# Closing layer normalisation and store moved from a stage of their own into the grouped-query attention stage

## The edit

The closing stage is gone. In the grouped-query stage, while a batch is worked on, the batch before is normalised in place in x: VectorE aggregates the statistics of both tiles and adds epsilon in slot 20, subtracts the mean and multiplies by the scale in slots 21 and 22; GpSimd takes the root as a power of -0.5 in slot 22, multiplies the tiles by it in slots 23 and 24 and adds the bias in slots 25 and 26; the sync engine's queue stores the two tiles at the end of its step. The last batch is finished behind the loop, tile by tile, with both large operations on VectorE. Scale and bias are loaded with the other constants at the start of the stage.

```diff
-def attention_stage(..., enc, heads, kv_heads, first_stage=False):
+def attention_stage(..., enc, heads, kv_heads, first_stage=False, final=None):
...
+    N_CONST = (7 if small else 4) + (2 if final else 0)
+    FINAL_SLOT = out_slots[3] + 5
...
     @block.sync
+        if final:
+            small_in += [(f_scale[:, :], row_of(final[0], D)), (f_bias[:, :], row_of(final[1], D))]
+        def store(t, b):
+            passed(sp, s.f_normed, at(b, TOK, t + 1), s.sp_passed)
+            n = at(b, TOK, t)
...
+                sp.dma_start(rows[bass.ds(n, 1)].rearrange("a p d -> p a d"), x[:, bass.ds(n, 1), :]).then_inc(s.stored, 16)
...
             for u in order:
                 stack(u, p)
+            if final and finish:
+                for t in range(TOK):
+                    store(t, prv(b))
...
     @block.gpsimd
+        def inverse_root(start, end, n):
+            pool.wait_ge(s.f_var_in, n)
+            nc.gpsimd.tensor_tensor(f_rstd[:, start:end], f_var[:, start:end], exponent[:, start:end],
+                                    ALU.pow).then_inc(s.f_rstd_in, 1)
+        def final_part(part, t, b):
+            n = at(b, TOK, t)
+            tile = x[:, n:n + 1, :] if isinstance(n, int) else x[:, bass.ds(n, 1), :]
+            if part == 0:
+                passed(pool, s.f_centred, at(b, TOK, t + 1), s.pool_passed)
+                nc.gpsimd.tensor_tensor(tile, tile, f_rstd[:, t:t + 1].rearrange("p (a d) -> p a d", a=1)
+                                        .broadcast_to([P, 1, D]), ALU.mult).then_inc(s.f_scaled, 1)
+            else:
+                passed(pool, s.f_scaled, at(b, TOK, t + 1), s.pool_passed)
+                nc.gpsimd.tensor_tensor(tile, tile, f_bias[:, :].rearrange("p (a d) -> p a d", a=1),
+                                        ALU.add).then_inc(s.f_normed, 1)
         def step(b, attend, project, finish):
             for t in range(NU if attend else SUM_LAG):
+                if final and attend and finish and t >= FINAL_SLOT:
+                    k = t - FINAL_SLOT
+                    if k == 0:
+                        inverse_root(0, TOK, at(prv(b), 1, 1))
+                        pool.wait_ge(s.f_rstd_in, at(prv(b), 1, 1))
+                    elif k <= 2 * TOK:
+                        final_part((k - 1) // TOK, (k - 1) % TOK, prv(b))
                 for u, ub in unit_at(t, SUM_LAG, b, attend, finish):
                     pool.wait_ge(s.inv_done, at(ub, NU, u + 1))
...
     @block.vector
+        def final_moments(start, end, b):
+            for t in range(start, end):
+                dve.wait_ge(s.f_stats_in, at(b, TOK, t + 1))
+                dve.sem_inc(s.dve_passed, 1)
+                nc.vector.bn_aggr(f_moments[:, t, :], f_stats[:, t, :]).then_inc(s.f_moments_in, 1)
+            dve.wait_ge(s.f_moments_in, at(b, TOK, end))
+            nc.vector.tensor_scalar(f_var[:, start:end], f_moments[:, start:end, 1], final[2], None,
+                                    ALU.add).then_inc(s.f_var_in, 1)
+        def centre(t, b):
+            tile = x_tile(at(b, TOK, t))
+            nc.vector.scalar_tensor_tensor(out=tile, in0=tile, scalar=f_moments[:, t, 0:1],
+                                           in1=f_scale[:, :].rearrange("p (a d) -> p a d", a=1),
+                                           op0=ALU.subtract, op1=ALU.mult).then_inc(s.f_centred, 1)
...
+                    if final and FINAL_SLOT - 1 <= t < FINAL_SLOT + TOK - 1:
+                        centre(t - FINAL_SLOT + 1, prv(b))
+                    if final and t == FINAL_SLOT - 2:
+                        final_moments(0, TOK, prv(b))
...
+            if not attend and final:
+                for t in range(TOK):
+                    add_out(t, prv(b))
+                    take_stats(t, prv(b))
+                    final_moments(t, t + 1, prv(b))
+                    if t > 0:
+                        last_tile(t - 1, prv(b))
+                last_tile(TOK - 1, prv(b))
...
-def last_norm(nc, ctx, shared, gamma, beta, out):
...
-                            enc=a["ctx_2048"], heads=32, kv_heads=8)
-        with stage_of(nc) as stage:
-            last_norm(nc, stage, shared, L1["gamma"], L1["beta"], out)
+                            enc=a["ctx_2048"], heads=32, kv_heads=8, final=(L1["gamma"], L1["beta"], 1e-6))
```

More of the change, by code:

```diff
@@ L141, in attention_stage @@
 def attention_stage(nc, ctx, name, shared, out, *, q_src, weights, biases, norm, mask, mask_kind,
-                    enc, heads, kv_heads, first_stage=False):
+                    enc, heads, kv_heads, first_stage=False, final=None):
     x, mean, rstd, stats, ident, banks = (shared[n] for n in ("x", "mean", "rstd", "stats", "ident", "banks"))
@@ L201, in attention_stage @@
         n_scale, n_bias = sb("n_scale", [P, D]), sb("n_bias", [P, D])
+    if final:
+        f_scale, f_bias, exponent = sb("f_scale", [P, D]), sb("f_bias", [P, D]), sb("exponent", [P, TOK])
+        f_stats, f_moments = sb("f_stats", [P, TOK, 6]), sb("f_moments", [P, TOK, 2])
+        f_var, f_rstd = sb("f_var", [P, TOK]), sb("f_rstd", [P, TOK])
     score_bank, pt_bank = banks[0:2], banks[2:4]
@@ L217, in attention_stage @@
         turned pt_even pt_odd pv_done ctx_high ctx_split out_done x_biased out_added stats_done
-        stack_zero sp_passed dve_passed""", w_in=w_in, enc_loaded=enc_loaded, stacked=stacked)
+        stack_zero sp_passed dve_passed pool_passed
+        exponent_in f_stats_in f_moments_in f_var_in f_rstd_in f_centred f_scaled f_normed stored""", w_in=w_in, enc_loaded=enc_loaded, stacked=stacked)
     if small:
@@ L253, in attention_stage @@
     N_DMA = {"q": 3, "k": 6 if small else 3}
-    N_CONST = 7 if small else 4
+    N_CONST = (7 if small else 4) + (2 if final else 0)
+    FINAL_SLOT = out_slots[3] + 5
     def in_slot(t, slot, b, attend, finish):
@@ L326, in _ @@
                 sp.dma_start(dst[:, :], row_of(src, D)).then_inc(s.norm_in, 16)
+        if final:
+            small_in += [(f_scale[:, :], row_of(final[0], D)), (f_bias[:, :], row_of(final[1], D))]
+        def store(t, b):
+            passed(sp, s.f_normed, at(b, TOK, t + 1), s.sp_passed)
+            n = at(b, TOK, t)
+            rows = out.rearrange("b (t p) d -> (b t) p d", p=P)
+            if isinstance(n, int):
+                sp.dma_start(rows[n], x[:, n, :]).then_inc(s.stored, 16)
+            else:
+                sp.dma_start(rows[bass.ds(n, 1)].rearrange("a p d -> p a d"), x[:, bass.ds(n, 1), :]).then_inc(s.stored, 16)
         def load_x(b):
@@ L403, in step @@
                 stack(u, p)
+            if final and finish:
+                for t in range(TOK):
+                    store(t, prv(b))
         over_batches(sp, step)
+        if final:
+            sp.wait_ge(s.stored, 16 * TILES)
     @block.gpsimd
@@ L419, in _ @@
             nc.gpsimd.memset(value[:, :, :, :, :], 0.0).then_inc(s.value_zero, 1)
+        if final:
+            nc.gpsimd.memset(exponent[:, :], -0.5).then_inc(s.exponent_in, 1)
         pool.wait_ge(s.const_in, 16 * N_CONST)
+        if final:
+            pool.wait_ge(s.exponent_in, 1)
         nc.gpsimd.tensor_scalar(q_bias[:, :], q_bias[:, :], QS, None, ALU.mult).then_inc(s.neg_bias, 1)
@@ L441, in _ @@
         over_batches(pool, step)
+        if final:
+            for t in range(TOK):
+                inverse_root(t, t + 1, BATCHES + t)
     @block.scalar
@@ L763, in take_stats, with x_tile, last_tile @@
             tile = x[:, n, :] if isinstance(n, int) else x[:, bass.ds(n, 1), :]
+            if final:
+                dve.sem_inc(s.dve_passed, 1)
+                nc.vector.bn_stats(f_stats[:, t, :], tile).then_inc(s.f_stats_in, 1)
+                return
             st = stats[:, n, :] if isinstance(n, int) else stats[:, bass.ds(n, 1), :]
             nc.vector.bn_stats(st, tile).then_inc(s.stats_done, 1)
+        def final_moments(start, end, b):
+            for t in range(start, end):
+                dve.wait_ge(s.f_stats_in, at(b, TOK, t + 1))
+                dve.sem_inc(s.dve_passed, 1)
+                nc.vector.bn_aggr(f_moments[:, t, :], f_stats[:, t, :]).then_inc(s.f_moments_in, 1)
+            dve.wait_ge(s.f_moments_in, at(b, TOK, end))
+            nc.vector.tensor_scalar(f_var[:, start:end], f_moments[:, start:end, 1], final[2], None,
+                                    ALU.add).then_inc(s.f_var_in, 1)
+        def x_tile(n):
+            return x[:, n:n + 1, :] if isinstance(n, int) else x[:, bass.ds(n, 1), :]
+        def centre(t, b):
[3 more added lines that the diff above has]
+                                           op0=ALU.subtract, op1=ALU.mult).then_inc(s.f_centred, 1)
+        def last_tile(t, b):
+            n = at(b, TOK, t)
+            nc.vector.scalar_tensor_tensor(out=x[:, n, :], in0=x[:, n, :], scalar=f_moments[:, t, 0:1], in1=f_scale[:, :],
+                                           op0=ALU.subtract, op1=ALU.mult).then_inc(s.f_centred, 1)
+            dve.wait_ge(s.f_rstd_in, BATCHES + t)
```

(9 more changed lines are left out.)

## What the kernel has to compute

```python
q = hidden_state @ Wq + bq            # 32 heads of 16
k = encoder_hidden_state @ Wk + bk    # 8 heads of 16
v = encoder_hidden_state @ Wv + bv
...
scores = jnp.einsum('bkgld,bksd->bkgls', q, k) * scale
scores = scores + encoder_attention_mask[:, :, None, :, :]
attn = jax.nn.softmax(scores, axis=-1)
out = jnp.einsum('bkgls,bksd->bkgld', attn, v)
out = out.transpose(0, 3, 1, 2, 4).reshape(b, l, H)
out = out @ Wo + bo
x = out + hidden_state
mu = jnp.mean(x, axis=-1, keepdims=True)
var = jnp.var(x, axis=-1, keepdims=True)
return (x - mu) * jax.lax.rsqrt(var + EPS) * gamma + beta
```

## Where the time went without the edit

| what | us |
|---|---|
| median of 3 runs | 1799.26 |
| the profiled execution's own time | 1803.7 |
| span of its profile | 1801.9 |
| TensorE busy in the span | 1525.0 |
| VectorE busy | 1315.5 |
| ScalarE busy | 1080.0 |
| GpSimd busy | 664.6 |

### Its profile

How to read it: one execution, slowest core, us unless ns; L and a number is a source line. 1 busy time by engine, 2 the same in 40 slices (tenths; PEclk the granted TensorE clock), 3 DMA queues, 4 the chain that set the end, 5 groups by cost and what they waited for, 6 DMA issues and landing times. The chain is left out here.

```text
span 1801.9 us, 37454 instructions
## 1 busy us (share of the span) xinstructions
PE 1525.0 (85%) x11072; PEld 1285.6 (71%) x11072; DVE 1315.5 (73%) x4111; ACT 1080.0 (60%) x3221; POOL 664.6 (37%) x600
## 2 busy tenths in 40 slices
PE   4899999975888889885499999998689989989981
PEld 4678777755777777774399999997577768767761
DVE  4889888865878887884756666655468778877886
ACT  3667776763666666663633333333377878877881
POOL 0444444440444443442100000001256656655673
PEclk9899999987999999997699999999699999999996
DMA  7222222215333332321500000000322231222102
GB/s 252 70 69 73 70 75 68 76 27 171 86 82 82 86 88 76 84 71 39 167 1 1 0 0 0 0 0 27 103 66 67 64 80 41 61 64 79 46 19 105
DMA packets 121547, 118.77 MB, mean 66 GB/s; under 512 B 26016, under 2 KB 102176, under 8 KB 121376
## 3 DMA queue, kind: packets, MB, share of 16 engines
q1 hardware_dynamic: 121376, 116.82, 23.5%
HBM read 40.19 MB, written 4.19 MB: 25 GB/s over the span
## 5 line engine op out<-in xcount | busy, mean ns | idle before, releaser
L436 POOL TENSOR_TENSOR gqa_prob<-gqa_prob,gqa_inv 128x512 f32<-128x512 f32 x256 | 264.2, 1045 | 206.5 <-DVE gqa_inv L769 205.9
L488 ACT ACTIVATE gqa_prob<-gqa_prob,gqa_neg_max 128x256 f32<-128x256 f32 x512 | 255.7, 503 | 39.0 <-DVE gqa_neg_max L778 38.2
L436 POOL TENSOR_TENSOR cross_prob<-cross_prob,cross_inv 128x512 f32<-128x512 f32 x128 | 142.4, 1112 | 245.3 <-DVE cross_inv L769 245.3
L778 DVE CUSTOM_DVE_ANT_0 gqa_prob<-bank,gqa_masks 128x256 f32<-128x256 f32 x512 | 194.5, 418 | 38.7 <-PE bank L584 32.2
L436 POOL TENSOR_TENSOR self_prob<-self_prob,self_inv 128x512 f32<-128x512 f32 x128 | 141.7, 1107 | 216.2 <-DVE self_inv L769 216.2
L974 ACT ACTIVATE mlp_ring<-bank,mlp_b_col 128x256 f32<-128x256 f32 x128 | 61.1, 478 | 209.9 <-DVE mlp_hid_lo L1069 120.1
L488 ACT ACTIVATE self_prob<-self_prob,self_neg_max 128x256 f32<-128x256 f32 x256 | 128.8, 506 | 75.5 <-DVE self_neg_max L778 75.4
L595 PE MATMUL bank<-ident,gqa_prob 128*128 128x128 f32 x1024 | 158.8, 279 | 14.4 <-DVE gqa_prob_t L787 8.1
L488 ACT ACTIVATE cross_prob<-cross_prob,cross_neg_max 128x256 f32<-128x256 f32 x256 | 128.5, 505 | 51.4 <-DVE cross_neg_max L778 51.0
L584 PE MATMUL bank<-gqa_k_stack,gqa_q_stack 96*128 96x256 f32 x512 | 129.1, 335 | 30.3 <-DVE gqa_neg_max L778 23.5
L92 PE MATMUL bank<-mlp_xt_hi,mlp_w_hi 128*128 128x256 f32 x512 | 145.9, 285 | 7.9 <-DVE mlp_xt_lo L1103 7.9
(11 more groups left out here) (192 smaller groups left out, 4907.0 us busy)
## 6 DMA issues: line engine op xcount, KB each, us to landing
self_k_stack<-self_part_hi SPq DMA_DIRECT2D x128, 64.0 KB, 2.0
self_q_stack<-self_part_hi SPq DMA_DIRECT2D x128, 64.0 KB, 2.0
cross_q_stack<-cross_part_hi SPq DMA_DIRECT2D x128, 64.0 KB, 2.0
cross_k_stack<-cross_part_hi SPq DMA_DIRECT2D x128, 64.0 KB, 2.0
mlp_ring<-in_L_xattn_w SPq DMA_DIRECT2D x32, 256.0 KB, 3.9
gqa_q_stack<-gqa_part_hi SPq DMA_DIRECT2D x128, 64.0 KB, 2.0
x<-in_x SPq DMA_DIRECT2D x8, 512.0 KB, 7.9
self_k_stack<-self_part_lo SPq DMA_DIRECT2D x64, 64.0 KB, 2.0
```

The lines of the kernel that those rows point to most:

```text
L436: nc.gpsimd.tensor_tensor(pr, pr, inv[:, u % PROBS, :].rearrange("p (t a) -> p t a", a=1) .broadcast_to([P, TOK, TOKENS]), ALU.mult).then_ ...
L488: ins = nc.scalar.activation(pr, pr, ACT.Exp, bias=neg_max[:, u % PROBS, h:h + 1], scale=-1.0, accum_out=sums[:, u % PROBS, h:h + 1])
L778: ins = nc.vector.tensor_tensor_reduce(out=prob[:, t % PROBS, h, :], in0=src, in1=offset[:, buf, h, :], scale=1.0, scalar=BIG, op0=ALU.add ...
```

## A guess before measuring

VectorE was taken to pace the end, while in the batch loop no engine idles long, TensorE busiest at 54.36 of 60 us. 1799 - 27 (end) + 14 (loop) + 1 (constants) = 1787 us, range 1774 to 1800.

## Measured

About level: a run takes 0.28% less time than it did.

The changed kernel takes 1796.56 us (median of 19 runs, 1789.54 to 1802.63) against 1801.8 us (median of 19) for the kernel before, run on the same chip: ratio 0.9972, interval 0.9961 to 0.9984, about 5 us faster.

What follows compares the result with a forecast made beforehand.

Steps and rivals of the forecast that it cites:

- 2 us each, 14 us in all: In the batch loop: the exposed cost of the work moved in, 2 us a batch over seven batches, 14 us.
- The end, 27 us saved: Closing stage after the last statistics: nearly all of it goes, the span ending near 1775 us, 27 us saved.
- The root, put at 0.75 us: The small root on GpSimd after the last aggregate: about 0.75 us, taken from its nearest row.
- GpSimd's backlog is "roughly what the lag of three slots covers": Loop, five neighbouring slots: 5.3 us of added GpSimd work leaves about 3 us backlog, roughly covered by the lag before transposes.
- VectorE's part, about 2 us a batch, only half hidden: Loop: two aggregates, an addition and two centring operations, about 2 us a batch, where VectorE is nearly full; half hidden.
- The strongest way to a slower kernel, a centring of 1.75 us beside GpSimd: Loop: centrings take 1.75 us, GpSimd's multiplications stretch, transposes wait; over 5 us a batch lost, 1809 us; slower given 0.09.
- 1 us for the two larger constants: Before the grouped-query stage: loading the two larger constants costs 1 us.

## Looking back

### Why the prediction was right in direction and wrong in size

The main cause of the measured outcome: the end gave back 26.8 us as forecast, but the loop lost 3.0 us a batch on average over seven batches, 21 us, where 2 us each, 14 us in all, had been forecast. Taken from and added to the 1801.8 us of the kernel before, these two give 1796.2 us, and 1796.56 were measured. Most of the loop's loss goes with GpSimd's work: with its four tile operations shrunk to 8 columns, and all else kept, the kernel took 1783.3 us against 1796.56, and with the same operations in every second slot 1784.33 us.

- **The end, 27 us saved: right.** From the last sum with x to the end of the span the time fell from 35.1 to 8.3 us. The root, put at 0.75 us by the row of another small operation, took 1.00 us for the last tile, hidden behind the centring.
- **GpSimd's backlog is "roughly what the lag of three slots covers": this step failed.** The prediction had GpSimd fall about 3 us behind, and held this covered by the three slots that lie between its multiplication of a head and TensorE's transposes of that head. The operations were sized rightly (0.70 for the root, 1.03 and 1.28 us for tiles), but the backlog was held against the lag as if the stretch around it had slack. It has little: the ten heads around the new work take the loop 14.5 us, and GpSimd now needs 15.9 us for them. It becomes the engine that sets the pace, five multiplications end back to back, and TensorE's transposes wait 1.4 us for one of them. From head 25 of a batch's 32 on the loop loses 2.2 us a batch, and shrinking GpSimd's tiles took that down to 0.4, nearly all of it in two batches in which TensorE's granted clock had fallen. GpSimd's mean busy share over the seven batches, 62% before and 69% after, hid this.
- **VectorE's part, about 2 us a batch, only half hidden: right in kind.** Its operations cost 1.2 us by head 20, and 0.65 us of that remained by head 24. With the centring shrunk to 8 columns the kernel took 1790.31 us, 6 us less.
- **TensorE's clock: not in the prediction.** In three of the seven batches it fell from its upper to its lower level just before head 25, in two of them behind a wait of TensorE for VectorE of 0.95 us, against 0.55 before the change; 1.3 to 1.5 us were lost at that head each time, 0.6 us a batch on average and a part of the 2.2 us. These batches lost no more in all than the others.
- **The strongest way to a slower kernel, a centring of 1.75 us beside GpSimd: it did not come, but its reverse did in part.** All 14 centring operations of the loop took 0.73 to 0.75 us; the GpSimd multiplications that ran beside them took 1.47 and 1.20 us instead of 1.04. With the centring shrunk to 8 columns, both took 1.04 again. So about 0.6 us a batch of GpSimd's backlog comes from VectorE; but with the centring shrunk the loop still lost 2.2 us a batch from head 25 on, so these 0.6 us did not decide it. Shrinking GpSimd's tiles saved 13 us, the centring 6, and both together only 16: with both small VectorE waited 1.6 to 3.5 us for the next batch's mask in three batches, which were 5.4 us late together by head 8.
- **1 us for the two larger constants: not seen.** From GpSimd's first row of the stage to the first reciprocal the kernel before took 44.3 us and the four variants of the changed kernel with small or spread operations, which load both constants, 44.2 to 44.5. The changed kernel itself took 41.6, for another reason, told in the last section.

The rows of all operations on x after the change, with the shortest, median and longest of each in ns, show the sizes:

```profile
L843 DVE SCALAR_TENSOR_TENSOR x<-x,gqa_f_moments,gqa_f_scale x14: 728/736/746, 1393.2 to 1756.7; 128x512 f32 x12, 128x512 f32<-128x512 f32 x2
L471 POOL TENSOR_TENSOR x<-x,gqa_f_rstd x14: 1033/1034/1037, 1396.8 to 1760.3; 128x512 f32 x12, 128x512 f32<-128x512 f32 x2
L475 POOL TENSOR_TENSOR x<-x,gqa_f_bias x14: 1269/1277/1289, 1400.8 to 1764.5; 128x512 f32 x12, 128x512 f32<-128x512 f32 x2
```

The Trainium skill, "SBUF — State Buffer", section "Who interferes with whom", says that a VectorE instruction with two SBUF inputs contends with a GpSimd instruction that reads SBUF, and that the order of issue decides who blocks. By that rule the trace agrees in the loop: all 14 centring operations started before the multiplications that ran beside them, 0.16 us before the first of each pair, and kept their 0.73 to 0.75 us, while the multiplications grew from 1.04 to 1.47 and 1.20 us. In the old closing stage, where both engines ran such operations back to back, both stretched: VectorE's from 0.74 to 1.75 us, GpSimd's addition of a row from 1.28, its time in the loop, to 1.59.

### What to carry to other kernels

A mean busy share over a loop says little about whether an engine can take more work: set the engine's own work for a few neighbouring slots against the time the loop takes for just those slots, and spread what is added until it fits. Work taken out of an end is worth its full time, work put in a loop is paid once for each turn: here seven turns of 3 us took back 21 of 27 us. A lag between engines covers a backlog only as far as the engine that fell behind can catch up: here, with a lag of three slots, TensorE still waited 1.4 us.

### What the runs showed of the hardware that was not expected

The profiled executions differ by 9.7 us and the medians by 5.2. Of the 9.7 us 1 us lies in the first batch of the grouped-query stage and about 3 us at the stage's start, which the change hardly touches; the 3 us go with TensorE's clock. Windows of that start show it, before and then after:

```profile
1255.00:1300.00 45.00, 21.66 (x120) 20.17 (x120) 15.86 (x45) 13.12 (x34) 10.80 (x6) 0.64 0.41 118
```

```profile
1255.00:1300.00 45.00, 21.58 (x134) 20.09 (x135) 17.43 (x52) 15.50 (x42) 12.76 (x9) 0.70 0.49 135
```

Here is the same matmul behind the same pause of 1.46 us, at the start of the key projection, before and then after:

```profile
1281.91 0.55 PE L92 MATMUL bank<-gqa_xt_hi,gqa_w_hi 128*128 128x256 f32 x1 [1.46 <-DVE gqa_xt_lo L740]
1282.26 0.41 PE L93 MATMUL bank<-gqa_xt_lo,gqa_w_hi 128*128 128x256 f32 x1
```

```profile
1281.13 0.35 PE L92 MATMUL bank<-gqa_xt_hi,gqa_w_hi 128*128 128x256 f32 x1 [1.46 <-DVE gqa_xt_lo L797]
1281.33 0.28 PE L93 MATMUL bank<-gqa_xt_lo,gqa_w_hi 128*128 128x256 f32 x1
```

The granted clock is 0.50 over the first rows and 1.00 over the second, the lower and the upper of the clock's two levels, 1.2 and 2.4 GHz, with 0.41 and 0.28 us for the second matmul: after nearly the same work before it, one execution was granted the upper level there and the other was not. The Trainium skill, "TensorE: Matmul & The Clock Gate", Part 1, says that the point of transition varies between runs of one kernel. The profiles of the four variants with small or spread operations fit: granted clocks of 0.61 to 0.65 in this window, and 44.2 to 44.5 us from GpSimd's first row of the stage to the first reciprocal, as in the kernel before. A difference of 5 us between two kernels with idle stretches is therefore read from medians, and the loop's loss from the loop's own rows.
